# Splitting the output weights later in the second step, and the projection behind the fourth job

**Profile.** One profiled execution on the slowest core, in us unless ns is written; L12 is line 12 of the kernel. 1 busy time (PEld: TensorE's weight loads), 2 busy tenths in 40 slices (PEclk: granted clock), 3 DMA queues, 4 the chain that ended last, 5 costly groups with the idle time before them and its releaser, 6 DMA issues.

```text
span 2000.2 us, 25738 instructions
## 1 busy us (share of the span) xinstructions
PE 1809.0 (90%) x9648; PEld 1431.4 (72%) x9648; DVE 1456.8 (73%) x1624; ACT 1189.1 (59%) x1466; POOL 915.5 (46%) x637
## 2 busy tenths in 40 slices
PE   7879898989989898789898998989898989598998
PEld 6668686868768686668687786868686868486584
DVE  4787778877787879687887778787877788744121
ACT  4767566766757575567667575657675667452020
POOL 3345355554535445344545454454453555344050
PEclk9989899999999899899999899989998999799999
DMA  4723334342434243343534342433443343432130
GB/s 150 233 84 121 109 106 145 100 156 92 149 88 164 74 139 118 95 130 118 175 105 142 97 155 79 152 99 104 132 122 108 109 142 101 132 90 79 34 108 21
DMA packets 166524, 232.93 MB, mean 116 GB/s; under 512 B 26272, under 2 KB 98592, under 8 KB 166144
## 3 DMA queue, kind: packets, MB, share of 16 engines
q1 hardware_dynamic: 166400, 231.28, 37.6%
HBM read 224.94 MB, written 6.29 MB: 116 GB/s over the span
## 4 chain that ended last, share of the span: by engine, by line
PE 75%; DVE 19%; issue 3%; ACT 2%; DMA 1%; POOL 0%; SPq 0%; DVEq 0%; POOLq 0%; ACTq 0%
PE ring L1081 39%; DVE wo L906 10%; PE ring L1121 7%; PE ring L1124 6%; PE ring L1127 6%; PE pB L1226 5%; PE ring L1101 4%; DVE cacc L772 3%; PE pA L1193 3%; PE pA L1207 3%; PE pA L1144 2%; DVE pB L823 1%; DVE y L830 1%; DVE ysq L865 1%; DVE pA L871 1%
## 5 line engine op out<-in xcount | busy, mean ns | idle before, releaser
L1081 PE MATMUL ring<-hid,w 128*128 128x512 f32 (+1 forms) x3984 | 961.3, 396 | 21.1 <-DVE hid L977 10.9
L1081 PEld LDWEIGHTS ring<-hid,w 128*128 128x128 f32 (+1 forms) x3984 | 742.4, 189 | 187.6 <-issue 16.8
L499 POOL TENSOR_TENSOR w<-w_room,w 128x512 fp32r<-128x512 f32 (+1 forms) x332 | 438.6, 1328 | 666.0 <-ACT w L604 665.4
L772 DVE SCALAR_TENSOR_TENSOR cacc<-ring,cpar,cacc 128x511 f32<-128x511 f32 (+2 forms) x480 | 358.5, 747 | 192.6 <-ACT cacc L614 177.8
L684 ACT ACTIVATE E<-E 128x1024 f32<-128x1024 f32 x128 | 135.3, 1057 | 183.5 <-DVE E L852 183.5
L614 ACT ACTIVATE cacc<-ring,cpar 128x512 f32<-128x512 f32 x160 | 124.0, 775 | 191.3 <-PE ring L1081 151.1
L1207 PE MATMUL pA<-xds,bT 128*128 128x512 f32 x192 | 118.1, 747 | 112.5 <-DVE xD L874 108.5
L622 ACT ACTIVATE xc<-cacc 128x512 f32<-128x512 f32 x160 | 102.6, 642 | 192.1 <-DVE cacc L772 192.0
L604 ACT ACTIVATE w<-w_room 128x512 fp32r<-128x512 f32 (+1 forms) x332 | 203.9, 620 | 3.7 <-DMA w_room<-w_pieces 3.6
L906 DVE SCALAR_TENSOR_TENSOR wo<-wo_room,chp,wo 128x512 fp32r<-128x512 f32 x128 | 201.2, 1629 | 0.0
L813 DVE TENSOR_TENSOR xdt<-pA,gst 128x1024 f32<-128x1024 f32 x64 | 78.1, 1220 | 116.0 <-PE pB L1226 88.7
(11 more groups left out here) (103 smaller groups left out, 2287.1 us busy)
## 6 DMA issues: line engine op xcount, KB each, us to landing
w_room<-w_pieces SPq DMA_DIRECT2D x288, 256.0 KB, 2.9
E<-cs_rows SPq DMA_DIRECT2D x128, 512.0 KB, 4.8
wo_room<-w_out SPq DMA_DIRECT2D x64, 512.0 KB, 5.6
ecsb<-ecs_rows SPq DMA_DIRECT2D x96, 256.0 KB, 4.3
w_room<-ffn_gate SPq DMA_DIRECT2D x20, 256.0 KB, 3.1
w_room<-ffn_up SPq DMA_DIRECT2D x20, 256.0 KB, 3.2
wo_room<-hid_t SPq DMA_DIRECT2D x2, 1024.0 KB, 6.2
acc<-hid_rows SPq DMA_DIRECT2D x8, 256.0 KB, 3.5
```

The source lines that it names most:

```text
L499: pool.tensor_tensor(w[:, k, 1, :, 0:r], w_room[:, k, 1, :, 0:r], w[:, k, 0, :, 0:r].bitcast(F32), ALU.subtract).then_inc(w_lo, 1)
L772: dve.scalar_tensor_tensor(out=o, in0=bank(job)[:, 0:S - d], scalar=cpar[:, u % 2, t, TAPS - 1 - d:TAPS - d], in1=o, op0=ALU.mult, op1=ALU ...
L1081: mm = pe.matmul(bank(job)[0:r, :], w[:, wslot(job), x, k, 0:r], hid[:, v, k, :], start=(i == 0), stop=(i == len(passes) - 1))
```

**Old kernel.**

| what | value |
|---|---|
| median of 3 runs | 2004.69 us (2003.1 to 2005.67) |
| the profiled execution | 2002.01 us, its span 2000.2 us |
| TensorE busy / VectorE busy | 1809.0 us (90%) / 1456.8 us (73%) |
| ScalarE busy / GpSimd busy | 1189.1 us (59%) / 915.5 us (46%) |
| chain that ended last: TensorE / VectorE | 75% / 19% |
| of it, VectorE's split of the output weights (L906) | 10% |

**Computes.**

```python
proj = hidden_states @ in_proj_w.T                 # [2, 512, 512] in
gate, xBC, dt = jnp.split(proj, [INTER, INTER + CONV_DIM], axis=-1)
xBC = jax.nn.silu(causal_conv(xBC, conv_w) + conv_b)     # 4 taps
x, Bm, Cm = jnp.split(xBC, ...)                    # 8 groups of 16 heads of 64
y = _ssd(x, Bm, Cm, D, dt, dt_bias)                # chunks of 128 tokens: scores, states, decay
yg = y * jax.nn.silu(gate)
rstd = jax.lax.rsqrt(jnp.mean(jnp.square(yg_by_group), axis=-1, keepdims=True) + EPS)
attn = ((yg_by_group * rstd) * norm_w) @ out_proj_w.T
x = _layernorm(x + attn)
x = _layernorm(x + W_down(silu(W_gate x) * (W_up x)))
```

**Change tried.** In the step q = 1 VectorE splits all eight tiles of `wo` in one go, behind the state's addition and the second half of the next step's exponents, and not four behind `finish_y` and four behind `off_diagonal`. In that step of every unit but the last TensorE runs the fourth job (`j[3]`) ahead of the square sum and the output projection, and the ring's order follows. In all steps the projection takes its passes in another order: the pass with the rests of the weights comes last, and waits for each tile by itself. ScalarE's scaling of the weights is where it was.

```diff
+        def late(n):
+            return n % CPB == 1 and n // CPB + 1 < U
...
         for n in range(NS):
             j = jobs_of(n)
-            order += j[0] + j[1] + j[2] + ([("p", n - 1)] if n else []) + j[3] + j[4]
+            p = [("p", n - 1)] if n else []
+            order += j[0] + j[1] + j[2] + (j[3] + p if late(n) else p + j[3]) + j[4]
...
                 scaled_x(n)
                 if n:
                     finish_y(n - 1)
-                if q == 1:
-                    scale_wo(u, 0, XT // 2)
                 evacuate(j[0])
                 b_and_c(n)
                 if q:
                     off_diagonal(n)
-                if q == 1:
-                    scale_wo(u, XT // 2, XT)
                 evacuate(j[1])
...
                 if n + 1 < NS:
                     exponents(n + 1, 1)
+                if q == 1:
+                    scale_wo(u, 0, XT)
                 if n:
                     mean_square(n - 1)
                 scores(n)
...
-                pe.wait_ge(wo_lo, XT * (u + 1))
-                for t in range(XT):
-                    pe.matmul(bank(job)[:, :], yhl[:, 0, t, :], wo[:, 1, t, :], start=False, stop=False)
                 pe.wait_ge(y_lo, n + 1)
                 for t in range(XT):
-                    mm = pe.matmul(bank(job)[:, :], yhl[:, 1, t, :], wo[:, 0, t, :], start=False,
+                    pe.matmul(bank(job)[:, :], yhl[:, 1, t, :], wo[:, 0, t, :], start=False, stop=False)
+                for t in range(XT):
+                    pe.wait_ge(wo_lo, XT * u + t + 1)
+                    mm = pe.matmul(bank(job)[:, :], yhl[:, 0, t, :], wo[:, 1, t, :], start=False,
                                    stop=(t == XT - 1))
...
                     mm.then_inc(st_mm, 1)
+                if late(n):
+                    run(j[3])
                 if n:
                     square_sum(n - 1)
                     project_out(n - 1)
-                run(j[3])
+                if not late(n):
+                    run(j[3])
                 run(j[4])
```

**Outcome.** Run time went down by 6.4%.

The kernel takes 1876.32 us after the change (median of 4 runs, 1874.78 to 1877.54), against 2005.18 us before in the same comparison: a ratio of 0.9358, 95% interval 0.9342 to 0.9374, 128.9 us less. The forecast was 1887, between 1866 and 1915.

What follows compares the result with a forecast made beforehand. VectorE was taken to bound the second step before and after. Gains of 113 us over 15 units (7.5 each) and 5 in the last made 118 in all, predicting 1887 us, range 1866 to 1915.

Steps and rivals of the forecast that it cites:

- VectorE sets the pace: Second step before the change: VectorE bounds it and TensorE waits, 7.31 us before the state's product and 1.05 before the square sum.
- The splits come back cheaper, 6.0 to 7.7 us: VectorE's second step: 12.7 us of splits leave and return at 0.75 to 0.96 us a tile, say 6.9 us.
- GpSimd has finished its subtractions by then: Second step, splits' new place: GpSimd, which worked through the first block of splits, is done, so the splits are cheaper.
- About 1 us is added before the taps: VectorE's second step: it reaches the third job before ScalarE has given the first tap, adding about 1 us.
- A wait of 2 to 4 us for the last rests, about 1 us for the scores: TensorE's second step after the change: it keeps these two waits, for the last weight rests and for the scores.
- 7.5 us over 15 units: Gain taken per second step in 15 units, between 8.6 us in the forecast's unit and 6.5 in a neighbour; 113 us.
- at full clock: A neighbouring unit where TensorE was not at a lower clock behind its waits; the same count gives 6.5 us there.
- 5 us for the last unit: Last unit: feed-forward tiles lose a wait for the splits, but the projection, still ahead of the fourth job, waits; gain 5 us.
- The way to the other side: Eight splits still cost 17.7 us, TensorE's clock falls, each unit loses about 2 us: 2035 us; slower by over 0.2%, chance 0.02.

**Why the prediction was right, and where its terms were off.**

The forecast was 1887 us, the result 1876.32 against 2005.18: a gain of 118 forecast, 128.9 measured. The main cause of the gain is that the second step of each unit is the longer of two paths, and the change shortens both: VectorE's way to the scores by cheaper splits, TensorE's way to y's product by putting the fourth job where it waited for the square sum, and the pass that needs the last split tiles at the end of the projection. The step fell from 35.0 to 26.5 us on average in the 14 middle units. Neither half does it: with TensorE's reordering alone the kernel took 1985.7 us; with the splits moved but the projection ahead of the fourth job 1928.83; with splits and jobs as changed, but the projection's pass with the weight rests second as before, behind one wait for all eight tiles, 1946.57.

**"VectorE sets the pace": right for the kernel after, incomplete for the one before.** Before, the scores ended at 674.0 and y's product began at 677.75; TensorE, held up by the square sum, was the later of the two. In that unit VectorE's way to the scores became 6.0 us shorter and the step 9.7; the other 3.7 are TensorE's. After the change VectorE is last, by 0.96 us, so the sum over VectorE's order gave the right end. The forecast had TensorE waiting about 1 us for the scores, and it did. But it gave the reordering that made TensorE ready in time no price, and named no path of TensorE's for the kernel before: that step was missing. Undoing the job order cost 52.5 us, undoing the pass order 70.3, and with the kernel before and only GpSimd's four large operations in that step cut to a few columns, which makes the splits cheap in their old place, it took 1946.69 us: VectorE had its scores 25.3 us into the step, and TensorE was 3.2 us behind them.

**"The splits come back cheaper, 6.0 to 7.7 us": right in kind, too high in size.** They took 5.38 us for eight tiles against 12.71 before, 1.5 less than the 6.9 that went into the sum. The error lies in the price of one: the forecast took a single instruction's duration, 0.75 us, as the floor, but back to back they start every 0.66 us (5.38 less 0.75, over seven), as their durations overlap. From its `xdt` to the last score VectorE took 24.2 us, where the sum had 25.4. So each middle unit gained 1.1 us more than was counted for its kind, and the 15 units together 126.4 us instead of 113; the first and third steps of all units gave 4.1 of that back. Between the medians the forecast was 10.9 short. That the price matters was shown directly: with each split doubled in its new place, 5.3 us more for VectorE in a step, the kernel took 1986.99 us.

**"GpSimd has finished its subtractions by then": right.** After the change GpSimd stood idle for 8.10 us around the block of splits. With GpSimd's large operations cut, four splits in the old place took 3.77 us instead of 8.86. The Trainium skill says in "SBUF — State Buffer", section "Who interferes with whom", that a VectorE instruction with two inputs in SBUF contends with a GpSimd instruction that reads SBUF, and one with at most one such input, outside the two-port modes, does not. This case agrees on both: the split, with two inputs in SBUF, took up to 2.87 us beside GpSimd and never over 0.753 in its new place, while three taps, which read one input from PSUM and one from SBUF, took 2.3 us in either kernel, GpSimd busy or not. GpSimd lost too: beside the splits its rests of y took 2.80 us, without them 2.41.

**"About 1 us is added before the taps": right.** The two waits for ScalarE's first tap are 0.29 and 0.74 us, 1.03 together.

**"A wait of 2 to 4 us for the last rests, about 1 us for the scores": the second right, the first only as a delay.** The pass with the rests is spread over 4.0 us instead of 2.0, so it ends 2.0 later than it could, but only four gaps of 0.16 us, 0.64 in all, show as waiting. TensorE's clock held through them, at 1.00. Y's product waits 0.96.

**"7.5 us over 15 units": a little low, 8.4.** The middle units have 8.5 on average, the first 7.3. In the forecast's own unit the step was to end 27.3 us after its `xdt`; in a unit after the change it ends 26.2 after it (503.99 to 530.23). The units at a granted clock of 0.81 before gave 9.7 where the forecast had 8.6. Those that it called "at full clock" were at 0.90, and gave 7.6 where it had 6.5.

**"5 us for the last unit": right for its second step, which gave 4.9.** Its first step took 2.5 longer, which the forecast did not have. TensorE waited 3.81 us in it before and after, but the granted clock of that step was 0.74 instead of 0.90. Why the clock fell for longer there is not shown.

**The way to the other side** supposed that the splits stay dear and the clock falls. It did not come, since in the new place each split took 0.75 us, but its mechanism was real: with each split doubled in the new place, so that the block took 10.6 us, the gain was down to 17 us and the granted clock of the run was 0.946, against 0.984 after the change and 0.951 before it.

**What to carry to other kernels.**

When one engine's block of work delays another, draw both paths to where they meet, and price the change on each; shortening one alone gave 18 us (TensorE's) or 57 us (VectorE's) here, both together 108 with the splits left in place and 129 with them moved. Before moving a block, look at what the neighbouring engine does beside it: the same eight instructions cost 12.7 or 5.4 us. Where a consumer must wait for a series of tiles, take the pass that needs them last and wait tile by tile, with other work ahead of it: with one wait for all of them, 5.1 us long, the clock fell behind it and the kernel was 70 us slower.

**What the runs showed of the hardware.**

- TensorE paid for its waits in clock as well, and not for all alike. Four gaps of 0.16 us between matmuls left the granted clock at 1.00. With the projection ahead of the fourth job it waited 1.46 us and then three times 0.16; the five matmuls behind that took 3.44 us at 0.50, and the next 12 took 4.48 us instead of 3.32, at 0.61. With each split doubled it waited some 0.83 us several times, and eight transposes took 1.91 us instead of 1.03. With one wait of 5.14 us for all tiles, the eight matmuls behind it took 3.78 us instead of 1.98, at 0.50, which is the lower of the two levels, 1.2 GHz instead of 2.4. With doubled splits 5.3 us of VectorE's time became 7.0 of the step's. The Trainium skill says in "TensorE: Matmul & The Clock Gate", section "Part 1: The HAM clock gate", that the clock follows how busy TensorE has lately been; the traces agree.
- One and the same wait does not always cost the same clock. In the kernel before, TensorE waited 7.31 us at the same place in two units, and the granted clock of the step was 0.90 in one and 0.81 in the other: 34.15 us against 36.25, with VectorE equally busy (31.0 and 31.1 us).
- A blocked VectorE instruction is shown as busy. The wait for GpSimd has no row of its own; it is seen only in the spread of one line's durations, 737 to 2869 ns for one shape, and a busy share of 73% before hid 115 us of it (201.2 us of splits against 86.1).
